# Splitting the negated score maxima as columns before the transposition, in a gated cross-attention and feed-forward block

## What was changed

VectorE splits the negated maxima in three bf16 parts while they are still columns (128 partitions, 3 x 16 values), at the end of step MX. TensorE then transposes all 48 columns with one bf16 matmul against a bf16 identity, which GpSimd makes once from the fp32 one. ScalarE copies the 48x128 result out of PSUM, and one DMA writes it to three rows of the stack, in place of three DMAs of one row each.

```diff
+        mparts = sb("mparts", [3 * H, 2, P], BF16)
+        msplit = sb("msplit", [P, 2, 3, H], BF16)
+        identb = sb("identb", [P, P], BF16)
...
 # SyncE, step MR
-                    sp.wait_ge(mparts_ready, HG * b + i + 1)
-                    for s in range(3):
-                        sp.dma_start(Qs[b % 2][KROWS + 1 + s:KROWS + 2 + s, 4 * i:4 * i + 4, :].rearrange(
-                            "p h t -> p (h t)"), mparts[:, i % 2, s, :]).then_inc(
-                                maxrow_loaded[b][i], 16)
+                    wait_drained(sp, "MR", b, i, 0)
+                    sp.dma_start(Qs[b % 2][KROWS + 1:KROWS + 4, 4 * i:4 * i + 4, :].rearrange(
+                        "p h t -> p (h t)"), mparts[:, i % 2, :]).then_inc(maxrow_loaded[b][i], 16)
...
 # GpSimd, after its last DMA issue
+            pool.wait_ge(loaded["ident"], 16)
+            pool.tensor_copy(identb[:, :], ident[:, :]).then_inc(identb_ready, 1)
...
 # ScalarE
+                elif name == "MR":
+                    n = HG * b + i
+                    if n >= 2:
+                        act.wait_ge(maxrow_loaded[(n - 2) // HG][(n - 2) % HG], 16)
+                    wait_filled(act, "MR", b, i, 0)
+                    drain(act.copy(mparts[:, i % 2, :], bank("MR", b, i, 0)[0:3 * H, 0:P]),
+                          "MR", b, i, 0)
...
 # VectorE, end of step MX; its step MR is gone
-                    dve.tensor_tensor(neg, neg, nokey[:, :], ALU.add).then_inc(negmax_ready, 1)
-                elif name == "MR":
+                    link(dve.tensor_tensor(neg, neg, nokey[:, :], ALU.add))
                     n = HG * b + i
                     if n >= 2:
-                        dve.wait_ge(maxrow_loaded[(n - 2) // HG][(n - 2) % HG], 48)
-                    wait_filled(dve, "MR", b, i, 0)
-                    pm = bank("MR", b, i, 0)[0:H, 0:P]
-                    mrow, part = mrest[:, :], mparts[:, i % 2]
-                    if n > 0:
-                        dve.wait_ge(mparts_ready, n)
-                    link(dve.tensor_copy(part[:, 0, :], pm))
-                    drain(dve.tensor_tensor(mrow, pm, part[:, 0, :], ALU.subtract), "MR", b, i, 0)
-                    wait_drained(dve, "MR", b, i, 0)
-                    link(dve.tensor_copy(part[:, 1, :], mrow))
-                    dve.tensor_tensor(part[:, 2, :], mrow, part[:, 1, :],
-                                      ALU.subtract).then_inc(mparts_ready, 1)
+                        wait_filled(dve, "MR", (n - 2) // HG, (n - 2) % HG, 0)
+                    part = msplit[:, i % 2]
+                    link(dve.tensor_copy(part[:, 0, :], neg))
+                    link(dve.tensor_tensor(mrest[:, :], neg, part[:, 0, :], ALU.subtract))
+                    link(dve.tensor_copy(part[:, 1, :], mrest[:, :]))
+                    dve.tensor_tensor(part[:, 2, :], mrest[:, :], part[:, 1, :],
+                                      ALU.subtract).then_inc(negmax_ready, 1)
...
 # TensorE, step MR
-                    fill(pe.transpose(dst[0:H, 0:P], negmax[:, H * i:H * (i + 1)],
-                                      ident[:, :]), name, b, i, 0)
+                    fill(pe.matmul(dst[0:3 * H, 0:P],
+                                   msplit[:, i % 2].rearrange("p s n -> p (s n)"), identb[:, :],
+                                   start=True, stop=True), name, b, i, 0)
```

More of the change, by code:

```diff
@@ L250, in flamingo_block @@
         rowmax = sb("rowmax", [P, H, NT])
-        mparts = sb("mparts", [H, 2, 3, P], BF16)
+        mparts = sb("mparts", [3 * H, 2, P], BF16)
+        msplit = sb("msplit", [P, 2, 3, H], BF16)
+        identb = sb("identb", [P, P], BF16)
         pool_tmp = sb("pool_tmp", [P, 2, D])
-        mrest = sb("mrest", [H, P])
+        mrest = sb("mrest", [P, H])
         nokey = sb("nokey", [P, H])
@@ L338, in flamingo_block @@
         pad_ready, const_ready = sem("pad_ready"), sem("const_ready")
-        negmax_ready, mparts_ready = sem("negmax_ready"), sem("mparts_ready")
+        negmax_ready, identb_ready = sem("negmax_ready"), sem("identb_ready")
         tanh_ready, down_staged = sem("tanh_ready"), sem("down_staged")
@@ L1229, in _ @@
                 elif name == "MR":
+                    if b == 0 and i == 0:
+                        pe.wait_ge(identb_ready, 1)
                     pe.wait_ge(negmax_ready, HG * b + i + 1)
                     dst = take(name, b, i, 0)
-                    fill(pe.transpose(dst[0:H, 0:P], negmax[:, H * i:H * (i + 1)],
-                                      ident[:, :]), name, b, i, 0)
+                    fill(pe.matmul(dst[0:3 * H, 0:P],
+                                   msplit[:, i % 2].rearrange("p s n -> p (s n)"), identb[:, :],
+                                   start=True, stop=True), name, b, i, 0)
                 elif name == "ST":
@@ L1239, in _ @@
                     if i % 10 == 0:
-                        pe.wait_ge(maxrow_loaded[b][i // 10], 48)
+                        pe.wait_ge(maxrow_loaded[b][i // 10], 16)
                     if n >= ST_RING:
```

## The program it belongs to

```python
x   = x + tanh(g_xattn) * attention(layernorm(x), ctx)     # x (4, 512, 256), ctx (4, 1024, 256), 16 heads of 16
out = x + tanh(g_ffn)   * ffn(layernorm(x))
# attention, for each batch and head
q, k, v = query @ Wq.T + bq, key @ Wk.T + bk, value @ Wv.T + bv
scores = q @ k.T * 16 ** -0.5       # causal mask and key padding set to the lowest float
attn   = softmax(scores)            # over the keys
out    = (attn @ v) @ Wo.T + bo
# ffn: W_exp (256 -> 1024), a butterfly of 10 stages, gelu, a second butterfly, W_con (1024 -> 256)
```

## Where the time went without the edit

| what | value |
|---|---|
| median of three runs | 462.79 us |
| the profiled execution's own time | 462.64 us |
| span of its profile | 460.9 us |
| TensorE matmul busy | 390.8 us (85%) |
| VectorE busy | 288.1 us (63%) |
| ScalarE busy | 204.9 us (44%) |
| GpSimd busy | 190.2 us (41%) |
| issue of the DMAs that write the parts into the stack | 48, median 589 ns each on SyncE's queue, 1.7 us to landing |
| second scoring's wait for these DMAs | 0.5 us, once |

### One profiled run, no edit

How to read it: one execution, slowest core, us unless ns; L and a number is a source line. 1 busy time by engine, 2 the same in 40 slices (tenths; PEclk the granted TensorE clock), 3 DMA queues, 4 the chain that set the end, 5 groups by cost and what they waited for, 6 DMA issues and landing times.

```text
span 460.9 us, 6568 instructions
## 1 busy us (share of the span) xinstructions
PE 390.8 (85%) x2030; PEld 224.2 (49%) x2031; DVE 288.1 (63%) x980; ACT 204.9 (44%) x346; POOL 190.2 (41%) x320
## 2 busy tenths in 40 slices
PE   7588898786898797698999798889999779789897
PEld 3363534453354454354467464335675333457456
DVE  5768978779987879765362789653738923015001
ACT  4330415269262643275633453665334466622420
POOL 8789333568975586143121134441212512211100
PEclk9787799797597899899999999999999899899999
DMA  8934695910138209275100076910000000000001
GB/s 269 179 112 133 90 187 119 125 39 1 31 110 113 29 4 133 50 90 58 39 20 18 13 93 93 119 22 0 25 26 2 0 3 1 1 23 8 18 4 41
DMA packets 30431, 28.13 MB, mean 61 GB/s; under 512 B 6706, under 2 KB 29688, under 8 KB 30268
## 3 DMA queue, kind: packets, MB, share of 16 engines
q1 hardware_dynamic: 29084, 26.60, 33.1%
q0 software_dynamic: 768, 0.59, 0.6%
q10 hardware_dynamic: 544, 0.52, 0.4%
HBM read 12.62 MB, written 2.10 MB: 32 GB/s over the span
## 4 chain that ended last, share of the span: by engine, by line
PE 58%; DVE 21%; ACT 8%; issue 4%; DMA 4%; SPq 2%; POOL 2%; ACTq 0%; DVEq 0%; POOLq 0%
PE ps_misc L1296 13%; PE ps_misc L1306 12%; PE ps_oacc L1269 6%; DVE ps_sm L947 5%; PE ps_st L1249 5%; PE ps_misc L1119 5%; PE ps_sm L1225 5%; PE ps_misc L1077 4%; PE ps_misc L1286 3%; PE ps_misc L1182 3%; DMA stack<-qp 2%; ACT probs L791 2%; DVE rest L896 2%; ACT L791 2%; SPq L536 2%
## 5 line engine op out<-in xcount | busy, mean ns | idle before, releaser
L947 DVE CUSTOM_DVE_ANT_0 ps_sm<-ps_sm,tri 128x384 f32<-128x384 f32 (+3 forms) x256 | 120.1, 513 | 48.5 <-PE ps_sm L1225 47.3
L675 POOL TENSOR_SCALAR_AFFINE_SELECT probs<-probs 128x256 f32<-128x256 f32 (+1 forms) x160 | 60.1, 380 | 209.2 <-ACT probs L791 206.0
L791 ACT ACTIVATE probs<-ps_st 128x512 f32<-128x512 f32 x160 | 89.6, 597 | 70.1 <-PE ps_st L1249 69.1
L1225 PE MATMUL ps_sm<-stack 97*128 97x384 bf16 (+3 forms) x256 | 64.8, 319 | 9.9 <-DVE rowmax L947 9.2
L1249 PE MATMUL ps_st<-stack 100*128 100x512 bf16 (+3 forms) x256 | 60.5, 317 | 12.1 <-ACT probs L791 11.2
L1296 PE MATMUL ps_misc<-xnT,Wu 128*128 128x512 f32 x128 | 58.3, 601 | 4.3 <-ACT hT L808 3.4
L1306 PE MATMUL ps_misc<-Wd,hT 128*128 128x256 f32 x256 | 57.9, 382 | 0.8 <-ACT hT L808 0.8
L1306 PEld LDWEIGHTS ps_misc<-Wd,hT 128*128 128x128 f32 x256 | 47.9, 190 | 9.7 <-ACT hT L808 1.7
L1269 PE MATMUL ps_oacc<-probs,Vs 128*32 128x256 f32 (+3 forms) x512 | 47.4, 467 | 1.1 <-POOL probs L675 0.9
L1225 PEld LDWEIGHTS ps_sm<-stack 97*128 97x128 bf16 x256 | 23.9, 102 | 49.3 <-DVE rowmax L947 22.4
L1013 DVE TENSOR_TENSOR ob<-ps_misc,X 128x256 f32<-128x256 f32 x16 | 6.8, 424 | 62.3 <-PE ps_misc L1306 62.3
(11 more groups left out here) (153 smaller groups left out, 586.9 us busy)
## 6 DMA issues: line engine op xcount, KB each, us to landing
stack<-kp SPq DMA_DIRECT2D x42, 128.0 KB
stack<-qp SPq DMA_DIRECT2D x42, 128.0 KB
ctxA<-in_ctx_dram SPq DMA_DIRECT2D x8, 512.0 KB, 5.5
X<-in_x_dram SPq DMA_DIRECT2D x4, 512.0 KB, 4.8
out_dram<-ob SPq DMA_DIRECT2D x16, 128.0 KB, 1.7
Wu<-in_L_ffn_W_exp_dram SPq DMA_DIRECT2D x1, 1024.0 KB, 8.5
Wd<-in_L_ffn_W_con_dram SPq DMA_DIRECT2D x1, 1024.0 KB, 10.3
stack<-kp SPq DMA_DIRECT2D x12, 64.0 KB, 2.9
```

What stands on the lines that cost most here:

```text
L675: pool.affine_select(out=v, in_=v, compare_op=ALU.is_ge, fill=0.0, base=0, pattern=[[0, nblk], [1, P]], channel_multiplier=-1).then_inc(ma ...
L791: act.activation(probs[:, T * (n % P_RING):T * (n % P_RING) + T], ST[n % ST_RING][:, :], ACT.Exp, scale=SCALE).then_inc(exp_done, 1)
L947: ins = dve.tensor_tensor_reduce(out=SM[n % SM_RING][:, at:at + w], in0=SM[n % SM_RING][:, at:at + w], in1=tri[:, T - w:T], scale=1.0, sca ...
L1225: ins = pe.matmul(SM[n % SM_RING][:, at:at + w], Qs[b % 2][0:KROWS + 1, hh, P * qt:P * qt + P], Ks[b % 2][0:KROWS + 1, hh, 0:w], start=Tru ...
```

## Measured

Run time went up by 2.8%.

The changed kernel took 475.27 us (median of four runs, 473.27 to 479.13) against 462.3 us for the kernel before (460.08 to 463.52, four runs). The ratio is 1.0285, with a 95% interval from 1.0236 to 1.0334. The profiled execution of the changed kernel is the longest of its four (479.13 us), so its trace shows somewhat more of a loss than the medians do.

A forecast was written before the change was run, and what follows sets the result against it. In the attention stages TensorE was taken to set most of the pace (58% of the chain), VectorE part (21%). The terms 1.2 + 1.9 + 1.1 - 0.3 - 1.0, about 3 us, were rounded to 3.3: 459.5 us, range 454.5 to 464.

The forecast's parts named there:

- the one term against the change: At the transposition, TensorE's matmul stands behind four more VectorE operations, 0.7 us later; at three to four places, 1 us more.
- VectorE's lighter load: Per head group on VectorE, some 0.35 us less, 5.6 us over the kernel; the chain's share gives about 1.2 us saved.
- TensorE's shorter matmul: fp32 transposition of 0.27 us becomes a bf16 matmul at a quarter of the time; 3.2 us in all, 1.9 us saved.
- The bank's earlier release: Bank comes free after a ScalarE copy, no longer behind VectorE's score maxima; TensorE's 1.1 us wait saved.
- ScalarE's copy: ScalarE's 16 copies out of PSUM, an estimated 0.25 us each, cost about 0.3 us of chain.
- The two DMA issues saved: On SyncE's queue, 1.2 us less a group; the reading scores waited 0.5 us once, so little comes of it.
- The other side: TensorE reaches the matmul before the split, ScalarE's copy delays exponentials: 0.7 us per group, 470 us; slower by over 1%: 0.12.

## Looking back

### Why the prediction was wrong

A saving of 3.3 us was forecast, to 459.5 us (the terms add up to 2.9 us). The kernel became 13 us slower, 475.27 us, and was outside the range of 454.5 to 464 us. The main cause is the place of the split on VectorE: four linked operations between the negated maxima and all that waits for VectorE next. With three of them three score steps later, writing to a scratch tile, at an equal VectorE busy time of 281 us, the kernel took 463.51 us, 1.0025 of the kernel before (0.9994 to 1.0056). With the four operations put into the kernel before, its later step cut to one cast and nothing else of the change, it took 476.57 us, ratio 1.0253. In both of these kernels parts two and three of the maximum are zero in the stack, and one is slow and the other not.

The step that failed is the price of the one term against the change, TensorE's matmul behind four more VectorE operations: 1 us was put for it, and the chain alone cost 13 us.

- **VectorE's lighter load.** The forecast took 5.6 us less VectorE work and gave the chain's share of it, 21%, as a saving. The work did fall, by 6.9 us, and nothing came back. Nor did it with all of the change but three of the four operations, where VectorE was busy for 272.3 us in place of 288.1 and the kernel took 463.76 us against 463.54. The share is an average over the run. What counts is how late VectorE is when others need it. The old place had cost TensorE one wait of 1.1 us by name; the new one stands ahead of the transposition and of the drains behind it.
- **The wait at the transposition, the step that failed.** It was put at 1 us more, at three to four places, from three waits that added up to 2.0 us before. The waits that name the split measured 4.6 us, so 2.6 us more, and with those under other names TensorE's idle time just ahead of the matmul went from 2.2 to 8.5 us. The price per place, 0.7 us estimated, was nearly right (four starts 0.21 us apart are 0.84 us). The waits by name left out the other side of it: a bank drained behind the chain. At the other transpositions TensorE's waits for the normalised outputs went from 1.9 to 5.0 us and for the values from 0.6 to 2.4 us, and no term of the sum held them. With the matmul alone moved two score steps further back its idle time fell to 2.7 us and the kernel stayed slow, 479.15 us, though with a new wait of 5.6 us; how the loss divides between the two sides stays open.
- **The clock.** The sum held no term for it. TensorE's granted clock fell from 0.926 to 0.907 in the profiled executions (over all of them 0.919 to 0.937 before and 0.906 to 0.913 after), some 20 us more at 1.2 GHz, and the same 2030 matmuls were busy for 8.8 us longer. That is about half of the 16.7 us between the two profiled spans. In two sets of executions of the kernel before, those granted 0.919 took on average 2.7 and 2.3 us longer than those granted 0.933; by that a fall of 0.019 goes with an estimated 3 to 4 us. What the clock alone is worth stays open; the windows at the end of this section show one stretch.
- **TensorE's shorter matmul.** It was taken at a quarter of its time, 0.2 us less in each of 16 groups, and 1.9 us in the sum, with no row for it. The recorded matmul went from 274 to 237 ns, 0.04 us less, 0.6 us in all.
- **The bank's earlier release.** The wait of 1.1 us for it went, as forecast. TensorE's trace now has a wait of 1.29 us for ScalarE's copy of the parts, but the kernel before had 1.34 us at the same place, for another copy of ScalarE. The gain was lost in the larger waits.
- **ScalarE's copy.** 0.25 us was estimated and 258 ns measured, and little came of it, as forecast. With the copy on VectorE the kernel took 477.47 us, no better.
- **The two DMA issues saved.** Little was expected, and rightly: with one DMA and the whole of the change but three of the four split operations the kernel took 463.76 us, ratio 1.0025 (0.9988 to 1.0063), so all the rest of the change is worth nothing that can be measured.
- **The other side.** The forecast named the right danger, TensorE at the matmul before the split is done, with 470 us, and held it for unlikely. It looked for 0.7 us in every group and for exponentials held back by ScalarE's copy. The trace has TensorE idle just ahead of the matmul by 0.9 us or more in six of sixteen groups, ScalarE's copy cost nothing that could be measured, and by the traces the rest went with VectorE's order and the clock.

The stretch behind one of these waits, in windows of the trace (from and to, length, then busy time and count of TensorE, its weight loads, VectorE, ScalarE and GpSimd, TensorE's granted clock, DMA share, GB/s). Before:

```profile
364.30:372.30 8.00, 6.85 (x24) 2.61 (x24) 4.48 (x19) 3.14 (x4) 0.72 (x2) 1.00 0.01 2
```

and in the changed kernel:

```profile
373.90:382.30 8.40, 7.79 (x19) 2.44 (x19) 3.58 (x15) 2.06 (x3) 0.26 (x1) 0.64 0.01 1
```

TensorE had 24 matmuls recorded in 8.0 us before, and 19 in 8.4 us after, at a granted clock of 0.64. But the kernel before had its low clock earlier on the same work: in the 5.1 us just ahead of this window it was granted 0.67, and the changed kernel 0.93 in the 6.1 us ahead of its own. Both had come out of the same gap of 2.91 us. From the start of that gap to the second group of feed-forward products, the kernel before took 14.5 us at 0.88, with TensorE busy for 10.2 us, and the changed one 17.7 us at 0.81, busy for 11.2. So of 3.2 us more, 2.2 are time without a matmul and 1.0 is busy time. What TensorE did just before the fall, on its timeline in the changed kernel (in brackets the idle time before an item, and its releaser):

```profile
370.81 0.39 PE L1230 MATMUL ps_sm<-stack 97*128 97x128 bf16 x2 [1.20 <-DVE rowmax L958]
...
372.36 0.39 PE L1230 MATMUL ps_sm<-stack 97*128 97x512 bf16 x1 [0.50 <-DVE rowmax L958]
...
373.94 0.30 PE L1239 MATMUL ps_misc<-identb,msplit 128*48 128x128 bf16 x1 [0.97 <-DVE msplit L980]
...
377.05 5.09 PE L1304 MATMUL ps_misc<-xnT,Wu 128*128 128x512 f32 x8
```

Three idle gaps, 2.67 us in all, stand within 4.4 us, and the eight feed-forward products behind them take 5.09 us, while the same eight took 3.67 us in the kernel before. With throw-away products put into the last of these gaps, and into five more over the kernel, one execution kept the gaps of 1.20 and 0.50 us here, the third shrank to 0.33 us, the clock stayed at 1.00 and the same eight took 3.67 us again; its mean clock was 0.921. The three other executions of that kernel were granted 0.910 to 0.913, near the changed kernel's 0.906 to 0.913, and its median is 474.82 us. So the gaps seem to have a part in this stretch, and for the whole kernel no gain from filling them is shown. The Trainium skill, page "TensorE: Matmul & The Clock Gate", section "Part 1: The HAM clock gate", has the same direction: the half-rate clock is the default, "and activity releases the throttle". In the two traces, 7.9 us more without a matmul came with some 20 us more at the lower level. By that page's way of pricing, half of the time spent at the lower level, 20 us more would cost an estimated 10 us; the busy time measured 8.8 us more.

### What to carry to other kernels

Between a producer and the engine that waits for it, count the linked operations and their distance (0.21 us each here), and then look at what stands behind them in the same engine's order: each of those is late by the same sum, and its waits have other names. Work taken off an engine is worth something only where somebody waited for that engine at that place (15.8 us less VectorE work than before bought nothing here). So look for a form that leaves one operation in the chain and has the rest where the next consumer is already served; no run here has such a form with all three parts kept. Look at TensorE's granted clock behind an idle gap as well, over several executions: 0.910 to 0.921 in four of the same kernel.

### What was not expected of the hardware

- A single bf16 matmul with 128 moving columns and 48 stationary ones was recorded at 216 ns at the least and 237 at the median, the fp32 one with 16 stationary ones at 274 ns. The Trainium skill, page "TensorE: Matmul & The Clock Gate", section "Single matmul latency", puts the latency of one bf16 matmul with 128 stationary columns at (398 + N) / 2.4 ns at the full clock, an estimated 219 ns for 128 moving columns; the shortest record here is 216.
- Linked VectorE operations of 128x16 each show 174 to 176 ns and start 0.21 us apart, so four of them hold the engine 0.84 us, though each has only 16 values per partition.
- The mean clock of one kernel differs between its executions: 0.919 to 0.937 for the kernel before, and 0.910 to 0.921 with throw-away products in six gaps. One profiled execution does not show a change of 0.01.
